# A new order of work on all engines for an adaptive-layer-norm transformer layer on eight cores

## Chip, cores and metric

The kernel runs on 8 cores of one Trainium2 chip, the same program on each, with one batch element per core. The time is device microseconds of the slowest core, and a run's number is a median over executions. Before the change it is 55.4 us (median of 3 runs, 55.38 to 55.48).

A core has five engines, each with its own instruction queue executed in order: PE (TensorE, matrix products and transposes), DVE (VectorE), ACT (ScalarE), POOL (GpSimd) and SP (here it only issues transfers). They wait for one another through semaphores.

## The reference

x is 1024 rows of 128 per core. One layer, with six modulation vectors from a condition vector c:

```
mod = (silu(c) @ wmod) in six parts: sa, ca, ga, sb, cb, gb
ga, gb = sign * max(|.|, 0.25)
h = layernorm(x) * (1 + ca) + sa
q, k, v = h @ Wq.T + bq, h @ Wk.T + bk, h @ Wv.T + bv
x = x + ga * softmax(causal(q @ k.T) / sqrt(128)) @ v
h = layernorm(x) * (1 + cb) + sb
y = relu(h @ W_fc.T)^2 @ W_proj.T          (128 -> 512 -> 128)
spikes = number of 5 leaky integrate-and-fire steps on y that fire
x = x + gb * spikes / 5
```

The five steps are a function of y alone, so the kernel counts how many of five fixed thresholds y exceeds.

## The kernel before

**Tiles.** The 1024 rows are eight tiles of 128 rows (0 to 7), in four chunks of two tiles (0 to 3). Everything is unrolled; there is no loop at run time. Each engine runs a list of named steps written out by hand at the end of its block, and that list is the order of the work. PE's results go to eight PSUM banks; the table STEPS (L102) gives each PE step its bank and its number, and before a step PE waits until the last reader of that bank's former contents has finished (free_bank, L338).

**First half.** For a chunk: DVE's statistics1 (L797), POOL's deviation1 (L1017, variance to the power -1/2), normalise1 to z1 (chunk 0 on ACT, L604, the others on DVE, L801), PE's transpose t1 (L398). M = Wq^T Wk is formed once (q_weight, L374), so that scores are (M h + a bias) times h. Products that need precision are split into a high and a low part in a faster format and take three matmuls (three, L300). Thus the transposed h of a chunk has key_high_part and key_whole on ACT (L621, L627) and key_low_part on DVE (L807) or, for chunk 0, on POOL (L1082); PE's query(c) (L407) has q_high_part on ACT and q_low_part on DVE. The low part of M is m_low_part on POOL (L1078). score(t) (L414) is the scores of tile t against all keys up to it, three matmuls for up to 512 keys and one that adds the causal mask; a score of five tiles or more takes two banks. DVE takes the row maximum (maximum, L817), ACT the exponential (L640). PE transposes the probabilities (transpose_probs, L430), DVE or ACT copy them (copy_probs), and attend(t) (L447) multiplies by the values. value_rows(c) (L438) needs Wv times the gate (weigh_value, on POOL, L1073).

**The modulation** comes in two parts: MODA (L358, shift and scale of the first norm) and MODB (L365, for the second norm and the gates), the second from a transfer of its own, value_sb. After MODB, ACT copies the gates (copy_gates, L598) and POOL runs a chain of five operations of 128x256 on them (gate_signs to gates, L1046 to L1067) and adds bias rows to x (add_bias_row).

**Second half.** first_residual(t) on DVE (L839) gives x1, then statistics2, deviation2 on POOL, normalise2 (chunk 1 on ACT, the rest on DVE), t2, and h2 in three pieces (h2_high_part, h2_whole_part, h2_low_part on ACT, DVE, POOL). up(c, u) (L467) is the first feed-forward product of a chunk in two units of six matmuls, each followed by rectify on ACT and square on ACT or DVE. down(o) (L478) is the second product of a part of the output: PARTS (L59) has seven parts, tiles 2 and 3 together and the others singly. For each part DVE adds five comparisons with the thresholds to count (threshold, L873), which begin_count on POOL (L1106) has filled with x1 / gate; gate_output multiplies by the gate, on POOL or DVE, and SP stores the part.

Warming matmuls (keep_busy, L344) run on PE while it waits for the first transfers: 10, 2 and 6 of them.

Of the kernel before, what the change touches and what calls it, by code (L numbers as in the profile page):

```python
# [8 lines left out]
ALU = mybir.AluOpType  # L9
# [35 lines left out]
def build(nc, first, x_rest, for_query, for_value, w_fc_t, w_proj_t, out):  # L45
# [4 lines left out]
    NF = F // P  # L50
# [8 lines left out]
    PARTS = [[0, 1], [1, 1], [2, 2], [4, 1], [5, 1], [6, 1], [7, 1]]  # L59
# [3 lines left out]
    ACT_NORM1 = [0]  # L63
    ACT_NORM2 = [1]

    POOL_SPLIT = [0]
# [25 lines left out]
    def part_rows(o):  # L92
# [38 lines left out]
    with ctx:  # L131
# [84 lines left out]
        shift1_step, shift2_step = sems("shift1_step"), sems("shift2_step")  # L216
        value_step, rows_step, wfc_step = sem("value_step"), sem("rows_step"), sem("wfc_step")

# [16 lines left out]
        relu_ready, act2_ready = sems("relu_ready"), sems("act2_ready")  # L235
# [40 lines left out]
        def _(sp):  # L276
# [8 lines left out]
            sp.dma_start(wfc_sb[:, :], w_fc_t).then_inc(fc_loaded, 16)  # L285
            store(2)
            store(4)
            store(1)
            store(0)
            store(3)  # L290
            store(6)
            store(5)
# [4 lines left out]
        def _(pe):  # L297
# [8 lines left out]
            def last_reader(step):  # L306
# [26 lines left out]
                if kind == "FC":  # L333
                    return relu_ready[rest[0]], rest[1] + 1
# [132 lines left out]
            def up(c, u):  # L467
                dst = free_bank(("FC", c, u))
                pe.wait_ge(wfc_step, 2 + u)
# [7 lines left out]

            def down(o):  # L478

                dst = free_bank(("DN", o))  # L480
                first, n = PARTS[o]
                c = chunk_of[first]
                pe.wait_ge(proj_loaded, 16)
                pe.wait_ge(act2_ready[c], UNITS)
                for i in range(n):
                    own = slice((first + i) * P - cols(c).start, (first + i + 1) * P - cols(c).start)
# [3 lines left out]
                last.then_inc(step_done, 1)  # L490
# [16 lines left out]
            score(3)  # L507
            query(3)
            score(2)
            score(4)  # L510
            score(1)
            score(6)
            score(7)
            value_rows(0)
            transpose_probs(4, 0)
            transpose_probs(3, 0)
            score(5)
            transpose_probs(6, 1)
            transpose_probs(7, 1)
            transpose_probs(2, 0)  # L520
            value_rows(2)
            value_rows(1)
            score(0)
            transpose_probs(4, 1)
            transpose_probs(6, 0)
            transpose_probs(5, 0)
            attend(2)
            attend(3)
# [3 lines left out]
            transpose_probs(1, 0)  # L532
            transpose_probs(0, 0)
            transpose_probs(7, 0)
            value_rows(3)
            attend(1)
            t2(1)
            attend(6)
            t2(2)
            attend(0)  # L540
            attend(7)
            up(1, 0)
            up(1, 1)
            up(2, 0)
            t2(0)
            up(2, 1)
            down(2)
            t2(3)
            up(0, 0)
            up(0, 1)  # L550
            down(4)
            up(3, 0)
            down(1)
            up(3, 1)
            down(0)
            down(3)
            down(6)
            down(5)

        @block.scalar  # L560
        def _(act):
# [36 lines left out]
            def copy_gates():  # L598
# [3 lines left out]
                    .then_inc(gate_loaded, 1)  # L602

            def normalise1(c):  # L604
                act.wait_ge(x_loaded[c], 16)
                act.wait_ge(shift1_step[c], 2)
                for t in tiles(c):
                    nc.scalar.activation(z1[:, t, :], x_tile(t), ACT.Identity, bias=shift1[:, t:t + 1],
# [582 lines left out]
```

## Time and profile before

| | before |
|---|---|
| median of 3 runs | 55.40 us |
| the profiled execution | 55.63 us |
| span of its slowest core (core 3) | 53.8 us |
| spans of the 8 cores | 52.8 to 53.8 us |
| busy, core 3: PE, DVE, ACT, POOL | 47.1, 42.2, 29.2, 24.8 us |

The span is from a core's first to its last instruction; the 1.8 us between it and the execution's own time lie around the program. All rows below have times in us from the start of the core's span. An instruction's start and its busy time are given; successive instructions of an engine overlap a little, so that the distance from start to start is shorter than the busy time.

### The profile page before, as it was taken

The numbers are of one execution on the slowest core, as the hardware profiler recorded it, in microseconds if no ns is written. First come the engines' busy times: TensorE is split into PE (matmuls) and PEld (weight loads), VectorE is DVE, ScalarE is ACT, GpSimd is POOL, SyncE is SP. The second block draws the span as 40 slices with busy tenths as digits, with TensorE's granted clock in tenths as the row PEclk, the third lists the DMA queues.
The fourth block names the chain that finished last, engine by engine and source line by source line (L and its number), as shares of the span: only waits on it lengthen the run. The fifth ranks groups of instructions, "written<-read, shape, count | busy, mean of one in ns | idle before, by whom it ended". The sixth has DMA issues, their size and how long they took to land.

```text
span 53.8 us, 1133 instructions; the slowest of 8 cores (52.8 to 53.8 us)
## 1 busy us (share of the span) xinstructions
PE 47.1 (88%) x346; PEld 40.7 (76%) x346; DVE 42.2 (78%) x147; ACT 29.2 (54%) x67; POOL 24.8 (46%) x53
## 2 busy tenths in 40 slices
PE   4999966898999999999999999999999999996000
PEld 2336634695788779999999979999999999995000
DVE  0036593997999779999995898899776999999940
ACT  0095819466997865954030690706999867900000
POOL 6606472499988697000056771688100500333300
PEclk9999999999999999999999999999999999999995
DMA  0597982000000000000000000000000000321131
GB/s 0 148 289 151 254 273 94 15 0 0 0 0 6 18 0 0 0 0 0 0 0 0 0 18 0 0 0 0 0 0 0 0 0 0 104 55 48 56 90 49
DMA packets 2166, 2.25 MB, mean 42 GB/s; under 512 B 240, under 2 KB 1648, under 8 KB 2160
## 3 DMA queue, kind: packets, MB, share of 16 engines
q1 hardware_dynamic: 1584, 1.19, 8.5%
q10 hardware_dynamic: 576, 0.98, 5.8%
q8 instruction: 3, 0.05, 0.4%
q14 instruction: 3, 0.02, 0.1%
HBM read 1.65 MB, written 0.52 MB: 40 GB/s over the span
## 4 chain that ended last, share of the span: by engine, by line
PE 52%; DVE 23%; DMA 14%; issue 4%; SPq 1%
PE psum L456 15%; DVE count L883 15%; DMA x_sb<-x_rest 14%; PE psum L434 7%; PE psum L302 7%; PE psum L304 6%; PE psum L303 6%; PE psum L488 3%; PE psum L444 3%; DVE z L804 3%; DVE y_out L891 2%; PE psum L464 1%; PE psum L428 1%; DVE stats L788 1%; DVE h L857 1%
## 5 line engine op out<-in xcount | busy, mean ns | idle before, releaser
L883 DVE SCALAR_TENSOR_TENSOR count<-psum,count 128x128 f32<-128x128 f32 (+1 forms) x35 | 8.7, 300 | 0.9 <-PE psum L488 0.6
L456 PE MATMUL psum<-values,probs_t 128*128 128x128 f32 x72 | 8.9, 276 | 0.1
L456 PEld LDWEIGHTS psum<-values,probs_t 128*128 128x128 f32 x72 | 8.4, 192 | 0.3 <-issue 0.3
L646 ACT ACTIVATE probs<-psum,neg_max 128x512 f32<-128x512 f32 (+7 forms) x8 | 5.9, 753 | 4.3 <-DVE neg_max L820 4.3
L488 PE MATMUL psum<-wproj_sb,act 128*128 128x128 f32 x64 | 7.9, 277 | 0.0
L488 PEld LDWEIGHTS psum<-wproj_sb,act 128*128 128x128 f32 x64 | 7.5, 192 | 0.0
L1109 POOL TENSOR_TENSOR count<-x,gb_inverse 128x128 f32<-128x128 f32 x8 | 3.7, 467 | 7.7 <-DVE x L843 7.7
L349 PE MATMUL psum<-const-bfloat16-1.0 128*128 128x512 bf16 x18 | 6.2, 498 | 0.8 <-PEq L1184 0.8
L820 DVE TENSOR_REDUCE neg_max<-psum 128x1 f32<-128x512 f32 (+7 forms) x8 | 5.8, 742 | 0.6 <-PE psum L428 0.6
L676 ACT ACTIVATE relu<-psum 128x512 f32<-128x512 f32 x8 | 4.7, 596 | 2.9 <-PE psum L304 2.5
L302 PE MATMUL psum<-h_h,wfc_h 128*128 128x256 f32 x16 | 4.9, 308 | 0.0
L434 PE MATMUL psum<-ident,probs 128*128 128x128 f32 x36 | 4.8, 273 | 0.0
L349 PEld LDWEIGHTS psum<-const-bfloat16-1.0 128*128 128x128 bf16 x18 | 2.1, 121 | 3.5 <-issue 3.0
L302 PE MATMUL psum<-key_h,q_h 128*128 128x512 f32 (+3 forms) x12 | 4.6, 383 | 0.0
L304 PE MATMUL psum<-h_l,wfc_h 128*128 128x256 f32 x16 | 4.5, 281 | 0.0
L303 PE MATMUL psum<-h_h,wfc_l 128*128 128x256 f32 x16 | 4.5, 280 | 0.0
L1116 POOL TENSOR_TENSOR y_out<-count,gb_row 128x128 f32<-128x128 f32 x4 | 1.8, 455 | 5.4 <-DVE count L883 5.4
L304 PE MATMUL psum<-key_l,q_h 128*128 128x512 f32 (+3 forms) x12 | 4.1, 342 | 0.0
L303 PE MATMUL psum<-key_h,q_l 128*128 128x512 f32 (+3 forms) x12 | 4.1, 341 | 0.0
L1023 POOL TENSOR_TENSOR rstd<-var,minus_half 128x2 f32<-128x2 f32 x4 | 2.8, 702 | 2.7 <-DVE var L795 2.6
L434 PEld LDWEIGHTS psum<-ident,probs 128*128 128x128 f32 x36 | 4.0, 141 | 0.0
L843 DVE SCALAR_TENSOR_TENSOR x<-psum,row_rec,x_res 128x128 f32<-128x128 f32 x8 | 2.8, 350 | 1.3 <-PE psum L456 0.8
(112 smaller groups left out, 109.5 us busy)
## 6 DMA issues: line engine op xcount, KB each, us to landing
out<-y_out SPq DMA_DIRECT2D x6, 64.0 KB, 1.6
value_sb<-for_value ACTq DMA_DIRECT2D x1, 320.0 KB, 7.7
query_sb<-for_query ACTq DMA_DIRECT2D x1, 256.0 KB, 3.1
x_sb<-x_rest SPq DMA_DIRECT2D x2, 128.0 KB, 6.2
wfc_sb<-w_fc_t SPq DMA_DIRECT2D x1, 256.0 KB, 7.9
wproj_sb<-w_proj_t ACTq DMA_DIRECT2D x1, 256.0 KB, 8.5
first_sb<-first SPq DMA_DIRECT2D x1, 136.0 KB, 2.8
x_sb<-x_rest ACTq DMA_DIRECT2D x1, 128.0 KB, 5.0
```

Of the source, the lines that this page charges most:

```text
L302: mm(dst, a_h, b_h, start=start, stop=False)
L303: mm(dst, a_l, b_h, start=False, stop=False)
L304: return mm(dst, a_h, b_l, start=False, stop=stop)
L349: mm(dst[:, 0:BANK], warm[:, 0:P], warm[:, :], start=True, stop=True)
L434: last = nc.tensor.transpose(dst[:, (kt % BLOCKS) * P:(kt % BLOCKS + 1) * P], probs[t][:, kt * P:(kt + 1) * P], ident[:, :])
L456: last = mm(dst[:, 0:D], probs_t[t][:, kt, :], values[:, kt, :], start=kt == 0, stop=kt == t)
L488: last = mm(dst[:, i * P:(i + 1) * P], act2[c][:, j, own], wproj_sb[:, j, :], start=j == 0, stop=j == NF - 1)
L646: nc.scalar.activation(dst, src, ACT.Exp, bias=neg_max[:, t:t + 1], accum_out=row_sum[:, t:t + 1])\
L676: nc.scalar.activation(relu[c][:, u * n:(u + 1) * n, :].rearrange("p j t -> p (j t)"), src[:, 0:n * width(c)], ACT.Relu).then_inc(relu_rea ...
L820: v.reduce_max(neg_max[:, t:t + 1], src, AX.XY if len(src.shape) == 3 else AX.X, negate=True)\
L883: v.scalar_tensor_tensor(count[:, own, :], src, thetas[n], count[:, own, :], ALU.is_gt, ALU.add).then_inc(output_step[o], 1)
L1109: g_.tensor_tensor(count[:, t, :], x1[:, t, :], gb_inverse[:, :], ALU.mult).then_inc(count_begun[t], 1)
```

## The change

Every engine's list is replaced by another order; what is computed stays the same.

- PE: Q(0) comes right after T1(1), ahead of MODB. S(0), S(1), S(2) and S(3) come first among the scores, woven between the later transposes. The attention order becomes 3, 2, 0, 1, 7, 6, 4, 5. The chunk order of the second half becomes 1, 0, 3, 2 (before 1, 2, 0, 3), with unit 1 of chunks 1, 0 and 3 ahead of unit 0. The warming matmuls become 10, 2, 3, 2, 1.
- PARTS has eight single tiles instead of seven parts, so 40 thresholds of 128 columns instead of 30 and five of 256.
- Moved from POOL to DVE: m_low_part, key_low_part(0), weigh_value, begin_count of tiles 0 to 3 and 7, h2_low_part(3); h2_low_part(2) goes to DVE and h2_low_part(0) to POOL.
- Moved to POOL: normalise1(0) (from ACT), normalise2(1) (from ACT), normalise2(2) (from DVE). ACT keeps only normalise2(3). gate_output of tiles 2, 3, 1, 0, 6, 7 is on POOL, 5 and 4 on DVE.
- key_whole(0) waits for key_low(0) like the other chunks, split_wfc goes from before the scores to after the exponentials of tiles 3 and 2, and its low parts on POOL come after the gates.
- wfc_low and relu_ready become semaphores per unit.

```diff
-    PARTS = [[0, 1], [1, 1], [2, 2], [4, 1], [5, 1], [6, 1], [7, 1]]
+    PARTS = [[0, 1], [1, 1], [2, 1], [3, 1], [4, 1], [5, 1], [6, 1], [7, 1]]
-    ACT_NORM1 = [0]
-    ACT_NORM2 = [1]
-    POOL_SPLIT = [0]
+    ACT_NORM1 = []
+    ACT_NORM2 = [3]
+    POOL_SPLIT = []
...
     # PE
-            keep_busy(6, ("T1", 0))
+            keep_busy(3, ("T1", 0))
             t1(0)
+            keep_busy(2, ("QBIAS",))
             q_bias_column()
+            keep_busy(1, ("T1", 1))
             t1(1)
+            query(0)
             modulation_b()
-            t1(2)
             bias_sum()
             query(1)
-            query(0)
+            score(0)
             t1(3)
+            score(1)
+            t1(2)
+            score(2)
+            query(3)
+            score(3)
             query(2)
...
+            up(1, 1)
+            t2(3)
+            up(1, 0)
+            up(0, 1)
+            up(0, 0)
+            up(3, 1)
+            t2(2)
+            up(3, 0)
+            down(3)
+            down(2)
+            down(0)
+            up(2, 0)
+            down(1)
+            up(2, 1)
+            down(6)
+            down(7)
+            down(5)
+            down(4)
...
     # DVE
             statistics1(2)
             modulation_a()
+            m_low_part()
             normalise1(1)
+            key_low_part(0)
             statistics1(3)
             key_low_part(1)
+            q_low_part(0)
             modulation_b()
             normalise1(3)
+            normalise1(2)
+            q_low_part(1)
+            maximum(0)
+            key_low_part(3)
...
     # POOL
+            def normalise1(c):
+                pool.wait_ge(rstd1_ready[c], 1)
+                for t in tiles(c):
+                    g_.tensor_scalar(z1[:, t, :], x_tile(t), mv1[:, t, 0:1], rstd1[:, t:t + 1],
+                                     ALU.subtract, ALU.mult).then_inc(z1_ready[c], 1)
...
+            normalise2(1)
+            deviation2(0)
+            begin_count(6)
+            deviation2(3)
+            h2_low_part(0)
+            deviation2(2)
+            normalise2(2)
             begin_count(4)
+            gate_output(2)
+            gate_output(3)
+            gate_output(1)
             begin_count(5)
```

## Rows read from the trace of the kernel before

**Rows 1.** The page's busy line of core 3 and two cores' spans and granted clocks

```profile
PE 47.1 (88%) x346; PEld 40.7 (76%) x346; DVE 42.2 (78%) x147; ACT 29.2 (54%) x67; POOL 24.8 (46%) x53
...
core 1: 53.4 us, clock 0.997
...
core 3: 53.8 us, clock 0.985
```

**Rows 2.** Chain of waits, core 3: start us, length us, what

```profile
1.63 7.58 DMA x_sb<-x_rest
...
40.83 0.44 DVE count L883
...
49.44 1.66 DVE count L883 x8
```

**Rows 3.** PE's waits, core 3: us in total, times, longest us

```profile
PE psum L370 <- DMA value_sb<-for_value: 0.5, 1, 0.5
PE psum L386 <- DVE shift_ab L768: 0.4, 1, 0.4
PE psum L404 <- DVE z L804: 0.4, 2, 0.2
```

**Rows 4.** PE's timeline, core 3: start us, busy us, line, operation [idle before]

```profile
7.93 0.35 PE L386 MATMUL psum<-shift_ab,m_sb 128*128 128x1 f32 x2 [0.42 <-DVE shift_ab L768]
...
9.44 0.70 PE L370 MATMUL psum<-value_sb,silu_wide 128*128 128x256 f32 x2 [0.53 <-DMA value_sb<-for_value]
...
12.94 0.36 PE L302 MATMUL psum<-key_h,m_h 128*128 128x256 f32 x1
...
16.12 0.36 PE L302 MATMUL psum<-key_h,q_h 128*128 128x256 f32 x1
...
16.60 0.47 PE L302 MATMUL psum<-key_h,q_h 128*128 128x512 f32 x1
...
45.60 3.74 PE L488 MATMUL psum<-wproj_sb,act 128*128 128x128 f32 x32
```

**Rows 5.** PE's timeline of core 1: transpose of chunk 3, last products

```profile
12.11 0.41 PE L404 MATMUL psum<-ident,z 128*128 128x128 f32 x2 [0.19 <-DVE z L804]
...
45.14 3.73 PE L488 MATMUL psum<-wproj_sb,act 128*128 128x128 f32 x32
```

**Rows 6.** DVE's timeline, core 3

```profile
9.22 0.49 DVE L788 BATCH_NORM_STATS2 stats<-x_sb 128x6 f32<-128x128 f32 x2 [0.88 <-DMA x_sb<-x_rest]
...
10.04 0.60 DVE L804 TENSOR_SCALAR z<-x_sb,mv,rstd 128x128 f32<-128x128 f32 x2
...
11.08 1.32 DVE L804 TENSOR_SCALAR z<-x_sb,mv,rstd 128x128 f32<-128x128 f32 x2
...
42.44 1.17 DVE L870 TENSOR_TENSOR act<-relu 128x512 f32<-128x512 f32 x1
...
51.54 0.29 DVE L891 TENSOR_TENSOR y_out<-count,gb_row 128x128 f32<-128x128 f32 x1
```

**Rows 7.** POOL's timeline, core 3

```profile
10.89 0.72 POOL L1085 TENSOR_TENSOR key_l<-key,key_h 128x256 fp32r<-128x256 f32 x1
11.58 0.74 POOL L1097 TENSOR_TENSOR wfc_l<-wfc_sb,wfc_h 128x256 fp32r<-128x256 f32 x1
12.29 0.86 POOL L1048 TENSOR_SCALAR gate_sign<-gate_raw 128x256 f32<-128x256 f32 x1
...
42.33 0.73 POOL L1091 TENSOR_TENSOR h_l<-h,h_h 128x256 fp32r<-128x256 f32 x1 [4.46 <-DVE h L857]
```

**Rows 8.** Groups by line and shape: xcount, busy us in all, mean ns, idle before

```profile
L883 DVE SCALAR_TENSOR_TENSOR count<-psum,count 128x128 f32<-128x128 f32 x30 | 6.8, 280 | 0.2
L814 DVE SCALAR_TENSOR_TENSOR q_l<-psum,q_bias,q_h 128x256 fp32r<-128x256 f32 x4 | 1.8, 473 | 0.0
L883 DVE SCALAR_TENSOR_TENSOR count<-psum,count 128x256 f32<-128x256 f32 x5 | 2.1, 416 | 0.7 <-PE psum L488 0.6
...
L1071 POOL TENSOR_SCALAR gb_row<-gate_rows 128x128 f32<-128x128 f32 x1 | 0.5, 543 | 0.0
```

More of the change, by code:

```diff
@@ L234, in build @@
         h2_high, h2_whole, h2_low = sems("h2_high"), sems("h2_whole"), sems("h2_low")
-        relu_ready, act2_ready = sems("relu_ready"), sems("act2_ready")
+        act2_ready = sems("act2_ready")
+        relu_ready = [sems(f"relu_ready{c}_", UNITS) for c in range(NC)]
         output_step = sems("output_step", NO)
@@ L285, in _ @@
             sp.dma_start(wfc_sb[:, :], w_fc_t).then_inc(fc_loaded, 16)
+            store(3)
+            store(0)
             store(2)
+            store(6)
+            store(7)
+            store(1)
+            store(5)
             store(4)
[L288 to L292, printed above, removed]
             sp.wait_ge(stored, 16 * NO)
@@ L476, in up, with products @@
                 last.then_inc(step_done, 1)
-            def down(o):
-                dst = free_bank(("DN", o))
+            def products(o, dst, c):
                 first, n = PARTS[o]
-                c = chunk_of[first]
-                pe.wait_ge(proj_loaded, 16)
                 pe.wait_ge(act2_ready[c], UNITS)
-                for i in range(n):
-                    own = slice((first + i) * P - cols(c).start, (first + i + 1) * P - cols(c).start)
+                for t in tiles(c):
+                    if t not in part_tiles(o):
+                        continue
+                    i = t - first
+                    own = slice(t * P - cols(c).start, (t + 1) * P - cols(c).start)
                     for j in range(NF):
@@ L489, in down @@
                                   start=j == 0, stop=j == NF - 1)
-                last.then_inc(step_done, 1)
+                return last
+            def down(o):
+                dst = free_bank(("DN", o))
+                pe.wait_ge(proj_loaded, 16)
+                products(o, dst, chunk_of[PARTS[o][0]]).then_inc(step_done, 1)
             keep_busy(10, ("M",))
@@ L602, in copy_gates @@
                     .then_inc(gate_loaded, 1)
[L604 to L608, printed above, removed]
-                                         scale=rstd1[:, t:t + 1]).then_inc(z1_ready[c], 1)
             def normalise2(c):
@@ L724, in _ @@
-            copy_probs(1, 0)
-            normalise2(1)
-            copy_probs(7, 0)
-            copy_probs(0, 0)
-            h2_high_part(1)
+            h2_high_part(1)
+            copy_probs(4, 1)
+            h2_whole_part(1)
+            copy_probs(5, 1)
+            h2_high_part(0)
+            normalise2(3)
+            h2_high_part(3)
+            rectify(1, 1)
+            square(1, 1)
+            rectify(1, 0)
+            rectify(0, 0)
+            rectify(0, 1)
+            rectify(3, 0)
@@ L744, in _ @@
-            square(3, 0)
-            rectify(3, 1)
-            square(3, 1)
         @block.vector
@@ L844, in first_residual, with begin_count @@
                                        ALU.mult, ALU.add).then_inc(x1_step[t], 1)
+            def begin_count(t):
+                dve.wait_ge(x1_step[t], 2)
+                dve.wait_ge(inverse_step, 1)
+                v.tensor_tensor(count[:, t, :], x1[:, t, :], gb_inverse[:, :], ALU.mult).then_inc(count_begun[t], 1)
             def statistics2(c):
@@ L954, in _ @@
-            square(1, 0)
-            normalise2(3)
-            h2_whole_part(0)
-            h2_low_part(0)
+            h2_low_part(1)
+            first_residual(4)
+            h2_whole_part(0)
+            begin_count(2)
+            first_residual(5)
+            begin_count(0)
+            statistics2(2)
+            h2_whole_part(3)
+            h2_low_part(3)
+            square(1, 0)
+            square(0, 0)
+            begin_count(7)
+            square(0, 1)
+            begin_count(3)
@@ L958, in _ @@
+            threshold(3, 0)
+            threshold(3, 1)
+            h2_low_part(2)
             threshold(2, 0)
+            threshold(3, 2)
             threshold(2, 1)
-            h2_whole_part(3)
+            threshold(0, 0)
+            threshold(3, 3)
             threshold(2, 2)
-            square(0, 0)
+            threshold(0, 1)
             threshold(2, 3)
-            threshold(4, 0)
+            threshold(0, 2)
             threshold(2, 4)
-            threshold(4, 1)
-            gate_output(2)
@@ L1029, in deviation1, with normalise2 @@
                         .then_inc(shift1_step[c], 1)
+            def normalise1(c):
+                pool.wait_ge(rstd1_ready[c], 1)
+                for t in tiles(c):
+                    g_.tensor_scalar(z1[:, t, :], x_tile(t), mv1[:, t, 0:1], rstd1[:, t:t + 1],
+                                     ALU.subtract, ALU.mult).then_inc(z1_ready[c], 1)
+            def normalise2(c):
+                pool.wait_ge(rstd2_ready[c], 1)
+                for t in tiles(c):
+                    g_.tensor_scalar(z2[:, t, :], x1[:, t, :], mv2[:, t, 0:1], rstd2[:, t:t + 1],
+                                     ALU.subtract, ALU.mult).then_inc(z2_ready[c], 1)
             def deviation2(c):
@@ L1119, in _ @@
             deviation1(0)
-            m_low_part()
+            normalise1(0)
             deviation1(1)
```

272 lines of the change are left out of this document (111 added, 161 removed), and 21 rows, old and new, of the table STEPS.

## The prediction

> **What bounds the kernel now.** I read the page's busy line and the span of each core first, then the chain of waits, then PE's waits and timeline, then DVE and POOL side by side. The busy line [rows 1] shows PE at 88% of the span of core 3, the slowest. The chain of waits [rows 2] has three stretches. The first is a transfer, the x chunk 3, that lands at 9.2 us; DVE's statistics of that chunk start at 9.22 [rows 6]. From the transpose of chunk 3 on, every piece up to 40.8 lies on PE, back to back. From 40.83 to the last output it lies on DVE, which counts spikes. At 49.44 the chain still runs over eight DVE counts, while PE's last product ends at 45.60 + 3.74 = 49.34 [rows 4]: the two engines are level there, DVE some 0.2 us behind (one count of the older part stands ahead of the first count of the last product). PE's waits [rows 3] sum to 0.5 + 0.4 + 0.4 = 1.3 us, all before 12.6 us. So only three things can be had: those 1.3 us, the 0.2 us of DVE's backlog at the end, and what an order adds or takes by making PE wait later.
>
> **A simple account.** PE does the same steps before and after, 18 warming matmuls included, so its end is the start of its unbroken stretch plus the work left. Before, after the transpose of chunk 3, Q(2) starts at 12.94 and PE ends at 49.34 [rows 4]: 36.40 us of work. In the new order the small scores S(0) and S(1) stand ahead of S(2); S(1) takes 16.12 to 16.60, 0.48 us [rows 4], and S(0) has the same four instructions. When S(2) starts, all transposes T1, both modulations, Q(0), Q(1), S(0) and S(1) are done, so 36.40 - 2 x 0.48 = 35.44 us are left. PE's new end is the start of S(2) + 35.44, if nothing else holds it.
>
> **When S(2) starts, core 3.** DVE's order up to modulation A is unchanged, and QBIAS waited for it: it starts at 7.93 again [rows 4]. Three of the six warming matmuls ahead of T1(0) go behind it; that only moves the hole of 0.4 us [rows 3]. On ACT bv_diagonal now goes ahead of silu_exp and makes silu 0.2 us later; DVE, busy with the statistics of chunk 2 until shift_ab is due, covers it, and where a late first transfer takes that cover away it costs those 0.2 us. m_low_part moves from POOL to DVE, a 128x128 operation like the count's, 0.28 us busy and 0.2 from start to start [rows 8], and pushes z of chunk 1 and T1(1) from 8.5 to 8.7. key_low_part(0) moves from POOL, where it took 10.89 to 11.61 [rows 7], to DVE ahead of statistics1(3): with 0.47 us as for q_l [rows 8] it ends near 9.0, inside the time DVE waited for chunk 3, so costs nothing on this core. Q(0) then fills the hole before the second modulation, which still starts at 9.44 with its transfer [rows 3, 4]. key_low(1) ends near 10.5, q_low(0) near 10.9, modulation_b near 11.0; BIAS and Q(1) run to 11.05, S(0) to 11.5. z of chunk 3 takes 11.0 to 11.6, T1(3) starts at 11.7 and S(1) ends at 12.45. Left alone, z of chunk 2 would be ready at 12.2, q_low(1) at 12.65, and S(2) would start at 12.75.
>
> It is not left alone. DVE's 128x128 normalisation pair takes 0.60 us at 10.04, but 1.32 at 11.08 [rows 6], where POOL has two 128x256 operations without a gap, 10.89 to 11.61 and 11.58 to 12.32 [rows 7]; each of the two ends just after one of POOL's. DVE's square (128x512) at 42.44 takes 1.17 [rows 6] beside POOL's h_l of 42.33 to 43.06 [rows 7], so it ends 0.55 us after that; DVE's q_l, which reads PSUM, isn't stretched. So an SBUF-to-SBUF operation of DVE waits until the POOL operation in progress ends. The new order gives POOL its gate chain early: modulation_b at 11.0, the gate copy to 11.45, gate_signs (0.86 us, 12.29 in the old order [rows 7]) from 11.5 to 12.36, exactly when z of chunk 2 is due. What these rows do not show is whether POOL's one-input forms hold DVE as its two-input ones do. From below that costs nothing (S(2) at 12.75), from above 0.86 less the little DVE had done: z(2) near 13.0, q_low(1) 13.4, S(2) at 13.5, 0.75 later. I take the upper end, as the only rows of a collision show a full wait.
>
> The Trainium skill's page "GPSIMD Engine Reference", section "Key points", says that GpSimd shares its SBUF interfaces with VectorE and that it contends with DVE instructions of a 2-port mode or with two SBUF inputs. By that rule it does not matter how many inputs POOL's instruction has, and the sum would be the upper end. The 1.32 us pair agrees with it.
>
> PE's end on core 3: 13.5 + 35.44 = 48.94, 0.40 earlier. **On core 1**, whose T1(3) starts at 12.11 and whose PE ends at 45.14 + 3.73 = 48.87 [rows 5], no transfer of chunk 3 is waited for, so the two low parts taken over by DVE (0.2 + 0.4) lie on its chain, and S(2) starts near 13.4. Its Q(2) started near 12.5, 36.37 us before its end: 13.4 + 36.37 - 0.96 = 48.81, 0.06 earlier.
>
> **The tail.** The part of two tiles becomes two single ones: five 256-wide counts of 0.42 us busy (0.33 apart) become ten of 0.28 (0.21 apart) [rows 8], 10 x 0.21 - 5 x 0.33 = +0.45 us of DVE. It is hidden: from the end of down(3) PE has seven products of 3.74 / 4 = 0.93 [rows 4] and two units of six matmuls at 0.12, together 8.0 us, while DVE has in that time some 33 counts x 0.21 and one low part of 0.4, 7.4 us. DVE then waits for PE, the backlog of 0.2 us goes, and after PE's last product stand ten instructions as before (down(4) instead of down(5)): from 49.44 + 0.21, where the older count is done, to 51.54 + 0.29 [rows 2, 6], 2.2 us, and the last store, 64 KB like before, the same 2.0 us to 53.8 [rows 1, 6]. Gain 0.2 us.
>
> **The middle and late order.** Laying the new order on PE at its old lengths and each operand's engine at the lengths of its rows, I find every operand of the scores, transposes and attention ready 0.3 to 0.8 us ahead of PE. ACT loses one normalisation; that is off the chain. The semaphores made per unit (wfc_low, relu_ready) only let unit 1 of a chunk go before unit 0, and the stores keep the order in which the parts end; both cost nothing. POOL's normalisation: 0.54 us a tile by gb_row [rows 8], bounds 0.43 (half of the 128x256 one) and 0.86. For chunk 0 even 2 x 0.86 ends before T1(0) could matter, since QBIAS waits till 7.93; for chunk 1 the slack is 0.9. Chunk 2, now last, is tight: statistics 36.1, deviation 36.85, z at 37.9 (37.7 to 38.6), PE there at 38.5. Beside it DVE has h2_low(3), due for up(3,1) 0.5 us later, and it and square(1,0) are SBUF-to-SBUF under POOL's normalise2(2), begin_count(4) and (5). By the collision above each may lose 0.5. I take 0.2 us of PE stall for it, between 0 and 0.8.
>
> **Sum.** Core 3: 53.8 - 0.40 - 0.2 + 0.2 = 53.4. Core 1: 53.4 - 0.06 - 0.2 + 0.2 = 53.35 [rows 1]. The slowest is 53.4, 0.4 less than 53.8. The profiled execution took 55.63 (its span plus 1.8 around it), the median is 55.40, so 55.23 for it and **55.0 us** for the median.
>
> **Rivals.**
> (a) POOL's one-input operations let DVE pass. S(2) at 12.75 on core 3 and 12.95 on core 1: core 1 gains 0.5 + 0.2, less 0.1, core 3 1.15 + 0.2, less 0.1; the slowest goes from 53.8 to 52.8, and the time to 54.4. For it: no row shows a one-input POOL operation stretching DVE. Against: POOL works on the same memory in both.
> (b) The lead is eaten by small waits: stalls of 0.5 to 0.7 in place of 0.2, from 0.3 us slacks that fail. 55.3 to 55.5.
> (c) Slower. The place is T2(2) and what hangs on it. Before, z of the last chunk was ready 1.9 us ahead of its transpose at 40.6; now its margin is 0.5 us at best. If POOL's normalisation takes 0.86 a tile and trades waits with DVE's h2_low(3), z(2) comes at 39.05, PE stalls 0.55, and h2_low(2), behind ACT's two parts and two counts in DVE's order, holds up(2,0) 0.4 more. With up(3,1) held 0.3, that is 1.25 against the 0.6 had: +0.65, near 56.0; it decides as soon as these stalls exceed 0.6. For it: h2_low's place behind five in-order steps. Against: POOL is otherwise idle there.
> (d) The clock. PE idles 0.8 us before QBIAS instead of 0.4; at the low level (1.2 GHz) what follows would take twice as long. The waits of 0.5 us at 9.44 were followed by full-speed work, so I fold this in (c).
>
> **Numbers.** Forecast 0.46, centre 55.0, own range 54.8 to 55.25; (a) 0.21; (b) 0.15; (c) 0.18. Some 0.2% (0.11 us) is what a measurement can tell, so faster takes the forecast, (a) and a little of (b): 0.69; same 0.12; slower 0.19. The range reaches to (a) and half way to (c): 54.3 to 55.7.
>
> **What would show it.** PE: Q(0) just before the value transfer lands; a wait of some 0.5 us at T1(2) or S(2), ended by DVE, and gate_sign at the same time as z on DVE, whose pair takes over 1 us (in (a) 0.60). S(2) near 13.5 on core 3-like cores. No PE idle from 14 to 37, then up to 0.5 us around up(3,1) and T2(2), ended by POOL's z or DVE's h_l. At the end the chain runs over PE's products, and only the last ten instructions lie on DVE. Wrong it is if PE waits in the attention stage, if DVE is still behind at the last product, or if down(6) waits for ACT's squares.

## The result: slower, and the profile after

The changed kernel takes 56.27 us (median; 56.19 to 56.30) where the kernel before takes 55.41 beside it on the same chip: a ratio of 1.0151, 95% interval 1.0133 to 1.0169. It is 0.86 us slower. The prediction was 55.0 us in a range of 54.3 to 55.7, with 0.69 on faster: wrong in sign and outside its range. The profiled execution took 56.19 us with a span of 54.3, against 55.63 and 53.8 before. All ratios here leave out executions in a slower state: those with one die at a lower granted clock, and those more than 1.5% above the fastest of their kernel.

The page's busy line and three of the spans, to lay beside [rows 1]:

```profile
PE 48.1 (89%) x346; PEld 40.7 (75%) x346; DVE 40.2 (74%) x152; ACT 29.8 (55%) x69; POOL 25.8 (48%) x50
...
core 1: 53.2 us, clock 1.000
...
core 3: 53.4 us, clock 0.980
...
core 7: 54.3 us, clock 0.994
```

PE has as many instructions as before, DVE is less busy (40.2 us against 42.2), and POOL, busy 1.0 us longer, is still idle for half of the span. No engine's total of work explains 0.9 us. Core 3 was the slowest before and has one of the shorter spans now. The chain of waits of core 7 (start, length, what) has a new start, to lay beside [rows 2]:

```profile
0.73 4.01 DMA first_sb<-first
4.76 0.49 DVE stats L808 x2
5.25 0.23 DVE mv L812 x2
5.76 0.73 POOL rstd L1055
6.58 1.59 POOL z L1066 x2
8.30 0.41 PE psum L409 x2
...
48.13 0.76 DVE count L908 x4
48.88 0.04 issue
48.93 0.74 DVE count L908 x4
49.67 0.05 issue
49.72 1.67 DVE count L908 x8
```

It no longer begins with chunk 3 of x but with the very first transfer, and goes through 1.59 us of POOL's normalisation. At the end DVE's counts come in groups of four with a small gap for issue between them: DVE is no longer behind PE until the last eight. PE's waits (us in total, times, longest), against [rows 3]:

```profile
PE psum L354 <- PEq L1209: 0.8, 1, 0.8
PE psum L409 <- POOL z L1066: 0.6, 1, 0.6
PE psum L469 <- POOL z L1072: 0.2, 1, 0.2
```

The three waits that the prediction wanted back are gone, 1.3 us of them, and 0.8 us behind POOL stand in their place. PE is later all the same: it is busy 1.0 us longer on the same 346 instructions (48.1 against 47.1), so the rest lies in small stretches, many of them inside what the profile counts as busy. The timelines of core 7 (start, busy, line, operation, idle before), PE first, then DVE, then POOL, against [rows 4 to 7]:

```profile
8.30 0.41 PE L409 MATMUL psum<-ident,z 128*128 128x128 f32 x2 [0.63 <-POOL z L1066]
...
13.43 0.42 PE L307 MATMUL psum<-key_h,q_h 128*128 128x384 f32 x1
...
46.14 3.74 PE L493 MATMUL psum<-wproj_sb,act 128*128 128x128 f32 x32
```

```profile
8.88 0.60 DVE L824 TENSOR_SCALAR z<-x_sb,mv,rstd 128x128 f32<-128x128 f32 x2 [0.68 <-POOL rstd L1055]
...
11.70 1.19 DVE L824 TENSOR_SCALAR z<-x_sb,mv,rstd 128x128 f32<-128x128 f32 x4
...
51.83 0.29 DVE L916 TENSOR_TENSOR y_out<-count,gb_row 128x128 f32<-128x128 f32 x1
```

```profile
5.76 0.72 POOL L1055 TENSOR_TENSOR rstd<-var,minus_half 128x2 f32<-128x2 f32 x1 [3.34 <-DVE var L815]
6.58 1.58 POOL L1066 TENSOR_SCALAR z<-first_sb,mv,rstd 128x128 f32<-128x128 f32 x2
8.12 1.39 POOL L1055 TENSOR_TENSOR rstd<-var,minus_half 128x2 f32<-128x2 f32 x2
...
12.35 0.92 POOL L1092 TENSOR_SCALAR gate_sign<-gate_raw 128x256 f32<-128x256 f32 x1 [0.90 <-ACT gate_raw L616]
```

POOL's two tiles of z take 1.58 us and hold up two things: T1(0) directly, and, because they stand ahead of it in POOL's queue, the power that makes rstd of chunk 1, for which DVE's z waits 0.68 us. DVE's four tiles of z at 11.70 go through in 1.19 us, 0.30 each on average; gate_sign starts at 12.35, too late to meet the first two. The view of all instructions that touch z (duration min/median/max in ns, first and last start) gives the three engines side by side:

```profile
L824 DVE TENSOR_SCALAR z<-x_sb,mv,rstd x6: 340/343/418, 8.9 to 12.5; 128x128 f32<-128x128 f32 x6
L1072 POOL TENSOR_SCALAR z<-x,mv,rstd x4: 794/798/809, 27.4 to 39.2; 128x128 f32<-128x128 f32 x4
...
L622 ACT ACTIVATE z<-x,shift,rstd x2: 480/488/497, 35.9 to 36.3; 128x128 f32<-128x128 f32 x2
```

**A clock for comparing cores.** The start of the first statistics, call it F, is where the first transfer has landed. Over the cores and kernels it lies anywhere from 3.5 to 5.2 us. In the changed kernel everything else follows it: on all eight cores T1(0) starts at F + 3.54 or 3.55, S(2) at F + 8.66 to 8.68, and PE ends at F + 45.09 to 45.13. Before, that holds for three of eight cores (PE's end F + 43.91 to 43.93, on the cores with F over 4.4); the others waited for something else, core 3 for chunk 3. So the comparison below is made from F, on cores where F is late, which are in general those that can be the slowest (core 3 of the profile before was the exception, and the 2.0 to 2.5 us between a core's last y_out and the end of its span add some scatter). The column S(2) compares kernels with the new order of PE only; in the old order Q(2) and S(3) stand ahead of S(2). "Tail" is from PE's end to the end of the last y_out. T1(0), T1(1), S(2) and PE's end are counted from F, in us.

| kernel | T1(0) | T1(1) | S(2) | PE's end | tail | ratio to before, interval |
|---|---|---|---|---|---|---|
| before | 3.40 | 4.07 | 9.16 | 43.91 | 2.50 | |
| after | 3.54 | 4.86 | 8.67 | 45.11 | 2.24 | 1.0151, 1.0133 to 1.0169 |
| e1, first z on ACT | 3.19 | 4.45 | 8.18 | 44.65 | 2.24 | 1.0109, 1.0071 to 1.0146 |
| e10, every z as before | 3.17 | 4.43 | 8.15 | 44.09 | 2.24 | 1.0016, 0.9988 to 1.0043 |
| e9, late ones on DVE | 3.19 | 4.45 | 8.18 | 44.34 | 2.24 | 1.0173, 1.0144 to 1.0202 |
| e5, as e9, z(2) on POOL | 3.20 | 4.45 | 8.20 | 45.96 | 2.24 | 1.0401, 1.0325 to 1.0478 |
| e2, no warming behind T1(0), six cores | 3.54 | 4.86 | 8.66 | 45.12 | 2.24 | 1.0306, 1.0232 to 1.0380 |
| e3, second z(1) on DVE | 3.54 | 4.86 | 8.66 | 45.32 | 2.24 | 1.0327, 1.0245 to 1.0408 |
| e4, before + first z on POOL | 3.55 | 5.30 | 10.40 | 45.15 | 2.50 | 1.0214, 1.0172 to 1.0256 |
| e6, before + single parts | 3.40 | 4.07 | 9.17 | 43.92 | 2.70 | 1.0008, 0.9968 to 1.0049 |
| e7, before + W_fc low late | 3.40 | 4.07 | 8.98 | 43.76 | 2.50 | 0.9996, 0.9957 to 1.0035 |

The change in these terms: PE's end + 1.20, tail - 0.26, together + 0.94 us from F to the last output; the time rose by 0.86.

### The profile page after: what moved, and what is told of

The parts are those of the page before. It is cut to its first block, busy times and chain, and to the rows that moved or that the text cites. A ratio compares the mean times of both kernels' runs of the same rounds, so it can differ in the third digit from the quotient of the medians.

```text
span 54.3 us, 1134 instructions; the slowest of 8 cores (53.1 to 54.3 us)
## 1 busy us (share of the span) xinstructions
PE 48.1 (89%) x346; PEld 40.7 (75%) x346; DVE 40.2 (74%) x152; ACT 29.8 (55%) x69; POOL 25.8 (48%) x50
## 3 DMA queue, kind: packets, MB, share of 16 engines
q1 hardware_dynamic: 1728, 1.19, 8.1%
## 4 chain that ended last, share of the span: by engine, by line
PE 66%; DVE 11%; POOL 9%; DMA 7%; issue 2%
PE psum L461 14%; PE psum L307 10%; PE psum L493 10%; PE psum L308 8%; PE psum L309 8%; DMA first_sb<-first 7%; DVE count L908 6%; PE psum L439 3%; POOL z L1072 3%; POOL z L1066 3%; PE psum L469 3%; PE psum L409 2%; DVE stats L808 2%; PE psum L449 2%; POOL rstd L1055 1%
## 5 line engine op out<-in xcount | busy, mean ns | idle before, releaser
L908 DVE SCALAR_TENSOR_TENSOR count<-psum,count 128x128 f32<-128x128 f32 x40 | 8.8, 283 | 0.3
L354 PE MATMUL psum<-const-bfloat16-1.0 128*128 128x512 bf16 x18 | 6.9, 524 | 0.8 <-PEq L1209 0.8
L661 ACT ACTIVATE probs_t<-psum 128x512 f32<-128x512 f32 (+3 forms) x9 | 4.0, 479 | 5.1 <-PE psum L439 5.1
L840 DVE TENSOR_REDUCE neg_max<-psum 128x1 f32<-128x128 f32 (+7 forms) x8 | 5.9, 742 | 1.0 <-PE psum L433 0.9
L654 ACT ACTIVATE probs<-psum,neg_max 128x128 f32<-128x128 f32 (+7 forms) x8 | 5.9, 741 | 1.0 <-DVE neg_max L840 0.8
L1081 POOL TENSOR_TENSOR rstd<-var,minus_half 128x2 f32<-128x2 f32 x4 | 2.9, 737 | 7.0 <-DVE var L815 7.0
L1145 POOL TENSOR_TENSOR y_out<-count,gb_row 128x128 f32<-128x128 f32 x6 | 2.7, 457 | 6.9 <-DVE count L908 6.9
L1055 POOL TENSOR_TENSOR rstd<-var,minus_half 128x2 f32<-128x2 f32 x4 | 2.8, 710 | 4.6 <-DVE var L815 4.6
```

The costliest lines, as they stand in the source:

```text
L354: mm(dst[:, 0:BANK], warm[:, 0:P], warm[:, :], start=True, stop=True)
L654: nc.scalar.activation(dst, src, ACT.Exp, bias=neg_max[:, t:t + 1], accum_out=row_sum[:, t:t + 1])\
L661: nc.scalar.activation(probs_t[t][:, h * BLOCKS:h * BLOCKS + n, :], src[:, 0:n * P].rearrange("p (k q) -> p k q", q=P), ACT.Copy)\
L840: v.reduce_max(neg_max[:, t:t + 1], src, AX.XY if len(src.shape) == 3 else AX.X, negate=True)\
L908: v.scalar_tensor_tensor(count[:, own, :], src, thetas[n], count[:, own, :], ALU.is_gt, ALU.add).then_inc(output_step[o], 1)
```

## The experiments

Theory P: POOL's normalisations are the loss. Its rivals: that the three warming matmuls moved behind T1(0) hold PE (W), that the order behind S(2) is itself slower (O), and the prediction's own collision of DVE with POOL (C).

**e1: the first normalisation of chunk 0 back on ScalarE.**

```diff
-    ACT_NORM1 = []
+    ACT_NORM1 = [0]
@@ scalar
             scale_m()
+            normalise1(0)
@@ gpsimd
             deviation1(0)
-            normalise1(0)
```

> The changed kernel with one thing undone: normalise1(0) is back on ACT (with GpSimd making the shift), so GpSimd's queue has only the small powers in the first 9 us. Theory P (GpSimd's normalisation takes 0.79 us a tile and stands ahead of the power of chunk 1 in GpSimd's queue): T1(0) comes 0.4 us earlier counted from the landing of the first transfer (3.15 instead of 3.54 us after it), z of chunk 1 on DVE 0.6 us earlier, Q(0) 0.4 us earlier, and the time falls by 0.4 us, 56.27 to about 55.9. Theory W (the three warming matmuls behind T1(0) cost 0.65 us and hold everything): T1(0) moves, T1(1) hardly, the time stays within 0.15 us of 56.27. Theory L (the loss lies after S(2), in waits of the later order): the same 56.27 within 0.1.

T1(0) starts 0.35 us earlier, T1(1) 0.41, S(2) 0.49, and PE ends 0.46 earlier than in the changed kernel, close to what P said. The ratio is 1.0109 in place of 1.0151, which is 0.2 us where 0.4 was expected; the two intervals just overlap, so that the size rests on the traces. PE's wait at T1(0), core 1:

```profile
8.13 0.41 PE L409 MATMUL psum<-ident,z 128*128 128x128 f32 x2 [0.29 <-ACT z L623]
```

By the traces, half a microsecond of the loss is this one move. The rest is elsewhere.

**e2: without the three warming matmuls behind T1(0).**

```diff
-            keep_busy(2, ("QBIAS",))
-            keep_busy(1, ("T1", 1))
```

> The changed kernel without the two warming matmuls ahead of QBIAS and the one ahead of T1(1); 15 warming matmuls are left. Theory P: T1(1) starts when z of chunk 1 is ready (0.15 us after it), so these three fill a hole and the time stays 56.27 within 0.1. Theory W: T1(1) starts 0.65 us earlier and the time falls by 0.4 to 0.65 us, to 55.6 to 55.9.

On six of eight cores T1(1) starts and PE ends where they did (F + 4.86 to 4.95, F + 45.09 to 45.18), so W falls: those matmuls hold nothing. The ratio is 1.0306 (1.0232 to 1.0380), worse than with them, where P expected no change, and core 1 shows a likely reason. The page's row of the granted clock for that core (40 slices of 1.40 us, in tenths), and its timeline:

```profile
PEclk9999999755999999999999999999999999999995
```

```profile
5.25 0.49 PE L383 MATMUL psum<-query_sb 128*128 128x128 f32 x2 [0.67 <-DMA query_sb<-for_query]
...
6.50 0.71 PE L360 MATMUL psum<-silu_wide,query_sb 128*128 128x128 f32 x4 [0.33 <-DVE silu_wide L772]
...
8.50 0.41 PE L409 MATMUL psum<-ident,z 128*128 128x128 f32 x2 [0.64 <-POOL z L1064]
...
9.82 0.41 PE L409 MATMUL psum<-ident,z 128*128 128x128 f32 x2 [0.57 <-DVE z L822]
...
10.65 1.04 PE L375 MATMUL psum<-value_sb,silu_wide 128*128 128x256 f32 x2
```

PE was idle 0.67, 0.33, 0.64 and 0.57 us before these steps; then the granted clock is at 0.5, the level of 1.2 GHz, from about 10.7 to 14 us, the pair of L375 takes 1.04 us where the changed kernel has 0.60, and this core's PE ends at F + 46.65, 1.5 us late. The Trainium skill, page "TensorE: Matmul & The Clock Gate", section "Part 1: The HAM clock gate", says that the low clock is the default and that PE's activity releases it. This row agrees as far as the clock fell after idle time, but the last three gaps alone do not decide it: core 6 of this trace was idle 0.40, 0.64 and 0.57 us before the same three steps and kept the full clock, as all seven other cores did.

The timed executions fit. Core 1 here has a mean granted clock of 0.959. In two of the three other executions of e2, at 56.88 and 57.19 us, the longest core (core 5, 55.0 and 55.3 us) has 0.968 and 0.965, and in the third, at 56.40 us, no core is under 0.977; in no execution of another kernel that a ratio here uses is a core under 0.974. So most of the excess of e2's ratio is probably this fall of the clock on one core. When it fell in those executions no trace shows.

**e3: the second normalisation of chunk 1 on VectorE.**

```diff
@@ vector
             copy_probs(7, 0)
+            normalise2(1)
             copy_values(3)
@@ gpsimd
             deviation2(1)
-            normalise2(1)
```

> The changed kernel with normalise2(1) on DVE (between the copies of the probabilities of tile 7 and the values of chunk 3) instead of GpSimd. The wait of PE at T2(1), 0.2 us idle and 0.36 us longer from PT(6,1) to T2(1), goes. Theory P (GpSimd's normalisations are late wherever PE follows them closely): 0.3 us less, about 55.95. If DVE has no room there, A(7) waits for the values of chunk 2 instead and the time stays.

The wait at T2(1) is gone, and PE ends 0.2 us later. One row of PE's waits says where it went:

```profile
PE psum L461 <- DVE values L852: 0.3, 1, 0.3
```

The two tiles of z now push copy_values on DVE, and A(7) waits for those, as the last sentence of the expectation allowed; the gain of 0.3 us that P named did not come. A wait was swapped for a later one. The ratio (1.0327) is more than 0.2 us of PE explains: the slowest cores of the executions behind it span 54.6, 54.7 and 55.4 us, against 54.3 to 54.4 in the changed kernel. That excess stays open.

**e4: the kernel before, with the first normalisation of chunk 0 on GpSimd and nothing else.** The edit is that of e1 in reverse.

> The kernel before with one part of the change alone: normalise1(0) on GpSimd instead of ACT, ahead of m_low_part and the power of chunk 1. Theory P: the power of chunk 1 comes after 1.6 us of normalisation, z of chunk 1 and with it DVE's whole list (statistics of chunk 3, z of chunks 2 and 3) 0.5 to 0.7 us later, and the time rises by 0.5 us, 55.4 to 55.9. Theories W and L: 55.4 within 0.15, as six warming matmuls cover T1(0).

PE ends at F + 45.15, 1.24 us later, ratio 1.0214. DVE and POOL of core 0:

```profile
9.55 0.60 DVE L803 TENSOR_SCALAR z<-x_sb,mv,rstd 128x128 f32<-128x128 f32 x2 [1.32 <-POOL rstd L1022]
```

```profile
6.80 1.60 POOL L1033 TENSOR_SCALAR z<-first_sb,mv,rstd 128x128 f32<-128x128 f32 x2
8.37 0.46 POOL L1085 TENSOR_TENSOR m_l<-m_sb,m_h 128x128 fp32r<-128x128 f32 x1
8.78 1.40 POOL L1022 TENSOR_TENSOR rstd<-var,minus_half 128x2 f32<-128x2 f32 x2
```

T1(0) moves by only 0.15 us, but T1(1) by 1.23: z stands ahead of m_l and of the two powers, so rstd of chunk 1 is ready 1.3 us after DVE wants it. The price of an instruction is here almost all in what stands behind it in its queue. In the new order the same move cost 0.5 and not 1.2 us. T1(1) lies 0.44 us earlier there than in e4 (F + 4.86 against 5.30), which is m_l, 0.46 us, that the new order had taken off POOL; and without the move T1(1) starts at F + 4.45 in the new order (e1) against 4.07 before, so that there was less to lose.

**e5: three waits repaired at once** (first z of chunk 0 on ScalarE, T2(1) behind A(7), second z of chunk 3 on VectorE).

```diff
+            normalise1(0)            # ScalarE, as in e1
...
             transpose_probs(6, 1)
-            t2(1)
             transpose_probs(4, 1)
             attend(7)
+            t2(1)
...
-            normalise2(3)            # ScalarE
+            normalise2(3)            # VectorE, behind h2_whole_part(0)
```

> The changed kernel with normalise1(0) back on ACT and two of its late waits taken away: T2(1) is issued after A(7), and normalise2(3) is on DVE after h2_whole(0) instead of behind GpSimd's shift on ACT. Theory late (PE loses about 0.4 us at PT(6,1) to T2(1), 0.15 to 0.3 at A(7) and 0.35 at up(1,1) to T2(3)): 0.5 to 0.7 us less than with normalise1(0) on ACT alone (ratio to before 1.011), so a ratio of 0.998 to 1.002. Theory early (what is left of the loss is made ahead of S(2)): no less than 1.008.

The worst of all, 1.0401, and neither theory had it. The repairs themselves gave something: PE reaches up(3,1), the step ahead of T2(2), at F + 33.83, 0.26 us earlier than in e1. Then it waits, on core 5 (PE's timeline, then POOL's, then DVE's):

```profile
41.41 0.41 PE L469 MATMUL psum<-ident,z 128*128 128x128 f32 x2 [1.44 <-POOL z L1080]
```

```profile
37.98 0.69 POOL L1089 TENSOR_TENSOR rstd<-var,minus_half 128x2 f32<-128x2 f32 x1 [1.64 <-DVE var L822]
38.78 2.48 POOL L1080 TENSOR_SCALAR z<-x,mv,rstd 128x128 f32<-128x128 f32 x2
```

```profile
39.26 1.29 DVE L902 TENSOR_TENSOR act<-relu 128x512 f32<-128x512 f32 x2 [0.38 <-ACT relu L691]
```

T2(2) is the place of the prediction's rival (c). POOL's pair of z took 2.48 us here against 1.59 in the changed kernel, and DVE's two-input products of 128x512 run in the middle of it. All of the excess is in one tile, by the view of the instructions that touch z (duration min/median/max in ns):

```profile
L1080 POOL TENSOR_SCALAR z<-x,mv,rstd x4: 793/800/1702, 27.3 to 39.6; 128x128 f32<-128x128 f32 x4
```

The changed kernel has the same products beside the same pair without any excess (core 7, DVE, then POOL):

```profile
39.60 1.56 DVE L895 TENSOR_TENSOR act<-relu 128x512 f32<-128x512 f32 x2 [0.49 <-ACT relu L684]
```

```profile
38.38 1.59 POOL L1072 TENSOR_SCALAR z<-x,mv,rstd 128x128 f32<-128x128 f32 x2
```

What differs is who starts first. There POOL's second tile is under way, from 39.18, when DVE's first product starts at 39.60; in e5 the second tile starts at 39.56, inside DVE's first product (39.26 to 39.95), a second one follows without a gap, and the tile ends 0.71 us after that one, at 41.26. All eight cores of e5 show the same. So being beside two-input products is not enough; this tile was held only where it started into them.

And T2(2) had no margin to begin with. In the changed kernel it starts 0.15 us after POOL's last z ends, the same distance as at T1(0), where PE did wait for POOL, and so it does in e1. In e5 DVE does z of chunk 3 ahead of the statistics of chunk 2, and POOL's z starts 0.43 us later than in e1 (F + 33.58 against 33.15), while PE comes 0.26 us earlier. So this z would have been some 0.5 us late even at its normal length; the held tile adds 0.9.

**e9: as e5, with z of chunk 2 on VectorE too.**

```diff
@@ vector
             h2_low_part(3)
+            normalise2(2)
             square(1, 0)
@@ gpsimd
             deviation2(2)
-            normalise2(2)
```

> The kernel of e5_late_waits with one more edit: the second normalisation of chunk 2 goes from GpSimd to VectorE, just behind h2_low_part(3). In e5_late_waits TensorE waited 1.4 us at T2(2) for GpSimd's z, whose two tiles took 2.48 us there and 1.59 in the changed kernel. Theory P (GpSimd's z is slow, and slower still beside VectorE's products of 128x512): the wait falls to 0.2 to 0.5 us (two tiles on VectorE take 0.7), TensorE ends 44.5 to 45.0 us after the first statistics begin (e5_late_waits: 46.0), ratio to the kernel before 1.005 to 1.02. Theory Q (statistics of chunk 2 are simply too late in VectorE's new order, whoever normalises): the wait stays over 1 us and TensorE ends at +45.7 or later, ratio over 1.03.

The trace goes as P says: no wait at T2(2), and PE ends at F + 44.34, 1.62 us earlier than in e5 and even below the 44.5 that was expected. So GpSimd's z caused that wait, not late statistics. The measured ratio, 1.0173, is inside P's range but worse than this trace: from F to the last output it has 46.58 us against 46.41 of the kernel before. Its profiled execution took 55.91 us with a span of 53.3, so 2.6 us lie outside the slowest core's span, where the kernel before has 1.8, the changed kernel 1.9 and e10 1.9. This is no accident of one execution: it is 2.56 to 2.84 us in all six executions of e9 and 2.27 to 2.70 in all four of e5, and 1.75 to 2.05 in those of the kernel before that the ratios use. About 0.75 us of e9's excess and 0.65 of e5's thus lie outside every core's span, and their ratios do not measure the order of work alone. What that time is, no view here shows; it stays open.

**e10: every normalisation on the engine it had before, the new order and the eight single parts kept.** The edits are those of e1, z of chunks 2 and 3 of the second as in e9, and z of chunk 1 of the second on ScalarE behind copy_probs(6, 0).

> The changed kernel with every normalisation on the engine that it had in the kernel before: chunk 0 of the first and chunk 1 of the second on ScalarE, chunks 2 and 3 of the second on VectorE, none on GpSimd; the new order of TensorE and the eight single parts stay. Theory P (the placement on GpSimd is most of the loss, 0.45 us of it ahead of S(2) and 0.3 to 0.5 behind it): TensorE ends 44.0 to 44.4 us after the first statistics begin (changed kernel 45.1, with the first on ScalarE alone 44.65), ratio 0.997 to 1.007. Theory O (the new order itself is slower than the old one, since VectorE is full behind S(2) and each z given to it delays something else): TensorE ends at +44.5 or later, ratio 1.007 or more.

55.25 us beside 55.15: ratio 1.0016, 0.9988 to 1.0043, no difference. PE ends at F + 44.09, tail 2.24: 46.33 from F, 0.08 less than before. P holds and O falls as stated: the new order, with its normalisations where they were, costs nothing, and brings nothing either. It is not free of loss, though: PE still ends 0.18 us later than before, and only the shorter tail (0.26 us) pays for that. PE's last row and the stretch where the prediction had put its collision, DVE and then POOL, core 1:

```profile
44.83 3.73 PE L493 MATMUL psum<-wproj_sb,act 128*128 128x128 f32 x32
```

```profile
10.89 1.19 DVE L832 TENSOR_SCALAR z<-x_sb,mv,rstd 128x128 f32<-128x128 f32 x4
```

```profile
11.54 0.92 POOL L1102 TENSOR_SCALAR gate_sign<-gate_raw 128x256 f32<-128x256 f32 x1 [0.88 <-ACT gate_raw L616]
```

Here gate_sign does run beside the last two of four tiles of z. The third takes 0.34 us as ever and the last 0.42, so this one-input POOL operation costs 0.08 us at most, where a wait for its end, as beside the two-input ones, would have cost 0.5 or more.

**e6, e7, e8: parts of the change on the kernel before.** e6 has the eight single parts; e7 moves the low halves of W_fc behind the gates on GpSimd; e8 does both.

```diff
@@ e6
-PARTS = [[0, 1], [1, 1], [2, 2], [4, 1], [5, 1], [6, 1], [7, 1]]
+PARTS = [[0, 1], [1, 1], [2, 1], [3, 1], [4, 1], [5, 1], [6, 1], [7, 1]]
@@ e7, gpsimd
-            split_wfc_low(1)
             gate_signs()
-            split_wfc_low(0)
...
             gate_b_fifth()
+            split_wfc_low(1)
+            split_wfc_low(0)
```

> The kernel before with eight single parts alone; down(3) gets bank 1, and its counts are woven with those of tile 2. DVE's counts rise by 0.45 us. In this order DVE is level with PE at the end (0.2 us behind), so if that is the bound the time rises by 0.2 to 0.45 us; if the shorter tail of the changed kernel (from PE's last products to DVE's last output 5.69 instead of 5.94 us) came from the single parts themselves, it falls by 0.2 us.

> The kernel before with one move on GpSimd: both low halves of W_fc come after gate_b_fifth, not among the gates. Theory C (an SBUF-to-SBUF operation of DVE waits for the two-input GpSimd operation in progress): the pair z of chunk 3, 1.32 us in the kernel before, now meets only the end of key_low(0) and takes 0.6 to 0.9 us; T1(3) and all behind it come 0.4 us earlier, 0.3 to 0.4 us less in the end. If the pair is long for another reason, it stays 1.3 us and the time with it.

> The kernel before with both the late halves of W_fc and the eight single parts. If the two are independent, the sum of their effects; if the single parts cost only because DVE is level with PE, the cost of the single parts stays in full when PE comes earlier (DVE's counts then bound the end), and the gain of the late halves vanishes.

All three are level with the kernel before (1.0008, 0.9996 and 1.0003 with intervals of 0.4%, 0.2 us, to either side). The times can't tell the effects expected of e6 and e7 from nothing; the traces can. In e6 the tail grows from 2.50 to 2.70 us. DVE's counts of core 4, in a window from 48 us on, show why:

```profile
47.77 3.05 DVE L885 SCALAR_TENSOR_TENSOR count<-psum,count 128x128 f32<-128x128 f32 x15
```

The fifteen counts of the window run without a gap: DVE is behind PE to the end, so its added work lies on the path. In e7 the pair of z that took 1.32 us beside key_l and wfc_l [rows 6, 7] takes, on core 0 beside key_l alone (DVE, then POOL):

```profile
10.39 0.88 DVE L804 TENSOR_SCALAR z<-x_sb,mv,rstd 128x128 f32<-128x128 f32 x2
```

```profile
10.20 0.72 POOL L1085 TENSOR_TENSOR key_l<-key,key_h 128x256 fp32r<-128x256 f32 x1
```

The collision with two-input POOL operations is real: one of them removed gives 0.44 us, and T1(3) starts 0.35 us earlier, as theory C said. Q(2) even starts 0.44 us earlier, but 0.20 of that is lost again before the next step, and PE's end moves by 0.15 us, not 0.3 to 0.4. In e8 both effects stand side by side: on the cores with late F PE ends at F + 43.72 to 43.74 and the tail is 2.70 us, so they add up to nothing.

## Why the prediction was wrong, step by step

**What bounds the kernel.** PE's unbroken stretch and the three early waits were read rightly. But two of the three waits were core 3's own. PE's waits on core 1 of the kernel before sum to 0.5 us, without the 0.8 us before its first instruction, which [rows 3] leave out too:

```profile
PE psum L355 <- DVE silu_wide L763: 0.3, 1, 0.3
PE psum L404 <- DVE z L804: 0.2, 1, 0.2
```

Core 3 of [rows 1] was slow through chunk 3 of x, and in the profile after, no core waits for that chunk: all eight follow F, and the slowest are those whose first transfer lands late. Core 3's gain thus was a gain on one core, and the time went by the cores with a late F, for which the prediction had next to nothing (0.06 us).

**When S(2) starts.** 13.5 was predicted for core 3 and 13.43 measured on core 7, which is an accident; core 3 itself has F + 8.66, 12.38. On core 1, whose F was 4.96, the prediction's 13.4 is F + 8.44; measured was F + 8.67. The right size came from two errors that cancel. "For chunk 0 even 2 x 0.86 ends before T1(0) could matter" failed twice: T1(0) waited 0.63 us for it, and the step looked at T1(0) alone, while the two tiles also stand ahead of the power of chunk 1 in POOL's queue. That costs 0.49 us at S(2) (e1), and up to 1.24 in another order (e4). The collision, counted at 0.75 us, didn't take place: gate_sign came at 12.35 and not at 11.5, when two of the four tiles of z were done, and e10 shows that it would have held them by less than 0.1 us. That "the only rows of a collision show a full wait" was true of two-input POOL operations alone. S(2) without both would be at F + 8.15 (e10), which for core 1 is 13.1, near the 12.95 that rival (a) gave it. Rival (a) was thus right on the mechanism, and its gain did not come.

**The cost of a normalisation on POOL.** Taken at 0.54 us a tile from gb_row [rows 8], bounds 0.43 and 0.86; measured 0.80. It was inside the bounds, but far nearer to the upper one, gate_sign's of [rows 7], than to the value taken.
**The middle and late order: the step that decides.** 0.2 us of stall was taken, with bounds 0 to 0.8. From S(2) to PE's end stood 35.44 us in the account; measured is 45.11 - 8.67 = 36.44, a full 1.0 us more, beyond the upper bound. It has two halves. In e10 the same stretch is 44.09 - 8.15 = 35.94: so 0.50 us were the second normalisations on POOL and ScalarE. By step they are T2(1), which comes 0.30 us later after its predecessor than in e10 (0.22 of it idle, for POOL's z), and T2(3), 0.21 us, whose z(3) went from DVE to ScalarE and so needs a mean's sign and a shift from POOL on top of the power. ScalarE had z of chunk 1 before, not of chunk 3, so "ACT loses one normalisation; that is off the chain" left out the one that it took over. The other 0.50 us stay with the order: against the lengths of before, the four steps S(2), Q(3), S(3) and Q(2) take 0.4 us longer, half of it in S(2) and half in Q(2), the rest is spread over V(1), the transposes and A(7), with no single wait long enough for the list of waits. What holds PE in these small pieces was not taken apart and stays open. "Ready 0.3 to 0.8 us ahead" was a laying out by hand of some sixty steps, and for these the slack wasn't there; the prediction's own sign of being wrong, PE waiting in the attention stage, shows at 29.12 us, at T2(1). Rival (c) was right that POOL's z for a transpose could decide, but T2(2), its place, cost next to nothing in the changed kernel; its margin was used up, and e5 made it wait 1.44 us. So the loss lies where (c) had no step, and that its "near 56.0" is the closest of the stated times to 56.27 is luck.

**The tail.** + 0.2 us of gain predicted, 0.26 measured, and the reason holds: the single parts alone cost 0.2 (e6), and only with the new order, where DVE has caught up with PE, are they hidden.

**The sum** for a core with late F: predicted - 0.06 - 0.2 + 0.2 = - 0.06; measured + 0.94. The difference of 1.00 is 0.23 at S(2) and 0.83 behind it (the account left 35.41 us there on core 1, and 0.2 of stall), less 0.06 at the tail. The sign was lost in the stretch behind S(2), where one of the smallest numbers had been written.

**The clock** stayed at full level in the changed kernel, as assumed: the page's row of it has a 9 in every slice but the last. The three matmuls moved behind T1(0), priced at nothing, may matter for it all the same: without them one core of e2 fell to the low level and lost 1.5 us. That is one core of one trace, with a mean clock in two more executions that fits.

## What to carry to other kernels

Price a moved instruction by what stands behind it in the queue it enters, not by its own reader alone: two tiles of z, 1.58 us long, delayed a power of 0.7 us that another engine needed. For a small stall summed over many hand-placed steps, take the upper bound seriously, and undo the placements on one engine before blaming the order. A repair brings the waiting engine earlier to its next operand, so look at that operand's margin before expecting the gain: T2(2) had none, and e5 lost more than it repaired. And find out which event sets the slowest core: a gain on a core that was slow for its own reason is no gain for the chip.

## What the runs showed of the hardware

- A POOL normalisation of 128x128 with two per-partition operands takes 0.79 to 0.82 us and 1.58 to 1.60 for two (one tile in e5 apart), against 0.34 on DVE and 0.49 on ACT.
- DVE and POOL can hold each other. DVE's one-input pair of z takes 1.32 us beside two two-input POOL operations of 128x256, 0.88 beside one, 0.60 beside none; beside the one-input gate_sign the last two of four tiles take 0.68 together (e10). The Trainium skill, page "GPSIMD Engine Reference", section "Key points", puts the condition on DVE's instruction; e7 and e10, where the same DVE instruction is held by one POOL form and hardly by the other, show that POOL's form counts too.
- In the other direction it matters who starts first: a POOL tile of z takes 0.80 us where DVE's two-input 128x512 product starts after it, and 1.70 where it starts inside one of two such products without a gap between them (e5, all eight cores).
- PE's clock fell to 1.2 GHz for 3.4 us on one core, after idle gaps of 0.67, 0.33, 0.64 and 0.57 us (e2); another core with 0.40, 0.64 and 0.57 kept 2.4 GHz.
- The time outside the slowest core's span is 1.75 to 2.05 us in the kernel before and 2.56 to 2.84 in e9, which compute the same; the cause is open.
